# Unread TensorE products placed in its waits, and the shared up products moved ahead of the router's logits, in a two-layer attention and expert kernel

### What is the reference?

```
x = x + _L0_xattn_ref(_layernorm(x), ctx, pos, pos, Wq, Wkv, Wout, bout)   # 32 heads of 8, rotary
x = x + _L0_ffn_ref(_layernorm(x), router_weight, e_bias, w_up, w_down, shared_up, shared_down)
x = x + _L1_xattn_ref(_layernorm(x), ctx, ...)                             # 16 heads of 16, normed heads
x = x + _L1_ffn_ref(_layernorm(x), gate_w, shared_gate_w, w13, w2, se_gate_up_w, se_down_w)
```

```
# L0 attention
q = rope((x @ Wq).reshape(b, n, 32, 8));  k, v = split(ctx @ Wkv);  k = rope(k)
w = softmax(einsum('bqhd,bkhd->bhqk', q, k) / sqrt(8));  return (w @ v) @ Wout + bout

# L0 experts: 16 experts of 128, top 2 within the 2 best of 4 groups, and a shared one of 512
scores = sigmoid(x @ router_weight.T);  topk_indices = _get_topk_indices(scores, e_bias)
routed = sum over experts of (relu(x @ w_up) ** 2 * combine) @ w_down
return routed + relu(x @ shared_up) ** 2 @ shared_down

# L1 experts: 60 experts of 176, top 4 of a softmax, and a gated shared one of 704
```

### What does the change do?

A helper `keep_running(nc, m, bank, count)` issues `count` f32 products of the identity with the identity (256 columns) into a bank that nobody reads. It adds 76 of them: 16 and 8 and 3 in `prep_l0`, 8 and 4 ahead of the first attention's pairs, 9 at the end of each attention, 5 and 7 at the start of the two routings. In the first routing `transpose_and_project` gets a callback: the first two `hidden` stand between the turned tiles and the logits, and with them go ScalarE's two Relus (ahead of the Sigmoid), three small loads on SP (behind the first two shared experts' weights), the values (one step later), and GpSimd's mask columns of `v1` (one tile behind each of eight routed units instead of all ahead of the shared experts).

```diff
--- before.py
+++ after.py
@@ -189,6 +189,12 @@
 def transposed_copy(nc, m, i, bank, dst):
     return nc.scalar.copy(dst[:, :, i * P:(i + 1) * P],
                           m.ps[:, bank, 0:D].rearrange("p (c t) -> p c t", c=KD))
+
+
+def keep_running(nc, m, bank, count):
+
+    for _ in range(count):
+        nc.tensor.matmul(m.ps[:, bank, 0:2 * P], m.ident[:], bcast(m.ident[:], 1, 2), start=True, stop=True)
 
 
 def matmul_tile(nc, out, xT, i, w, bias=None, ones=None):
@@ -295,6 +301,9 @@
         pe.wait_ge(ld_ctx, 16)
         pe.wait_ge(ld_wkv, 16)
         for i in range(NT):
+            if i == 2:
+                pe.wait_ge(ld_const, 32)
+                keep_running(nc, m, 4, 16)
             if i >= 2:
                 pe.wait_ge(v_copied, i - 1)
                 pe.wait_ge(rot_ready, i - 1)
@@ -303,7 +312,6 @@
                                        wkv[:, side * D:(side + 1) * D], start=True, stop=True)
             ins.then_inc(kv_ps, 1)
         pe.wait_ge(v_copied, NT)
-        pe.wait_ge(ld_const, 32)
         pe.wait_ge(ld_wq, 16)
         for i in range(NT + 1):
             if i == 3:
@@ -320,9 +328,12 @@
             if i >= 1:
                 t = i - 1
                 pe.wait_ge(xt_ready, t + 1)
+                if t == 2:
+                    keep_running(nc, m, 2, 8)
                 if t >= 2:
                     pe.wait_ge(rot_ready, NT + t - 1)
                 matmul_tile(nc, ps[:, 4 + t % 2, 0:D], m.xT, t, wq).then_inc(q_ps, 1)
+        keep_running(nc, m, 2, 3)
         for s in Q_SPLITS[2:4]:
             split_tensor(nc, pe, m, s, rot_done, rest_ready).then_inc(split_ps, 1)
 
@@ -710,6 +721,8 @@
                     pe.wait_ge(out_used, i)
                 matmul_tile(nc, ps[:, out_bank(i) + 1, 0:D], m.xT, i, ow).then_inc(out_ps, 1)
 
+            if lay is L0:
+                keep_running(nc, m, 2, 8)
             for n in range(AHEAD * UP):
                 if lay is L0 and n == 2:
                     pe.wait_ge(m.rest_ready, len(SPLITS))
@@ -722,6 +735,8 @@
                 if n == UP:
                     if late is not None:
                         pe.wait_ge(late.cent, 2)
+                    if lay is L0:
+                        keep_running(nc, m, 6, 4)
                     transposed_maxima(0)
                 if late is not None and n == UP:
                     pe.wait_ge(negT_ready, 1)
@@ -744,16 +759,20 @@
                         transposed_maxima(n // UP + 1)
                 if n >= LAG and (n - LAG + 1) % (CT // 2) == 0 and n - LAG < PAIRS:
                     values((n - LAG + 1) // (CT // 2) - 1)
+                if n >= PAIRS:
+                    keep_running(nc, m, 2, 1)
                 if turn_at(n) is not None:
                     token_sums(turn_at(n))
                 if 0 < n - OUT <= NT - 2:
                     projected(n - OUT - 1)
                 if 0 <= n - OUT < NT - 2:
                     transposed(n - OUT)
+            keep_running(nc, m, 2, 3)
             for i in (NT - 2, NT - 1):
                 transposed(i)
             for i in (NT - 2, NT - 1):
                 projected(i)
+            keep_running(nc, m, 2, 3)
 
         @block.vector
         def _(dve):
@@ -960,10 +979,11 @@
         @block.sync
         def _(sp):
             sp.dma_start(rw[:], io["L0_router_T"].rearrange("(c p) n -> p c n", p=P)).then_inc(ld, 16)
-            sp.dma_start(bias[:], io["L0_ffn_e_bias"].partition_broadcast(P)).then_inc(ld, 16)
-            sp.dma_start(iota[:], io["iota"][0:E0].partition_broadcast(P)).then_inc(ld, 16)
-            sp.dma_start(later[:], io["later"].partition_broadcast(P)).then_inc(ld, 16)
             for e in range(SH0):
+                if e == 2:
+                    sp.dma_start(bias[:], io["L0_ffn_e_bias"].partition_broadcast(P)).then_inc(ld, 16)
+                    sp.dma_start(iota[:], io["iota"][0:E0].partition_broadcast(P)).then_inc(ld, 16)
+                    sp.dma_start(later[:], io["later"].partition_broadcast(P)).then_inc(ld, 16)
                 sp.dma_start(sup[:, e, :, :].rearrange("p c n -> p (c n)"), io["L0_w"][E0 + e, :, 0:KD * I0]
                              ).then_inc(s_loaded[e], 16)
                 sp.dma_start(sdown[:, e, :], io["L0_w"][E0 + e, :, KD * I0:KD * I0 + D]).then_inc(s_loaded[e], 16)
@@ -990,8 +1010,6 @@
 
         @block.tensor
         def _(pe):
-            transpose_and_project(nc, pe, m, xn_ready, xt_ps, xt_ready, rw, E0, logit_ps, 6, ld, 64)
-
             def hidden(n):
                 half, e = n // SH0, n % SH0
                 pe.wait_ge(s_loaded[e], 32)
@@ -1023,12 +1041,16 @@
                     ins = nc.tensor.matmul(ps[:, 7, D:2 * D], ctxT_dca[:, i // 2, :], vw[:, 1, :], start=True, stop=True)
                 ins.then_inc(v_ps, 1)
 
-            hidden(0)
+            keep_running(nc, m, 2, 5)
+            transpose_and_project(nc, pe, m, xn_ready, xt_ps, xt_ready, rw, E0, logit_ps, 6, ld, 64,
+                                  lambda: (hidden(0), hidden(1)))
             for n in range(2 * SH0):
-                if n + 1 < 2 * SH0:
+                if 1 < n + 1 < 2 * SH0:
                     hidden(n + 1)
                 outputs(n)
-                values(n)
+                if n >= 1:
+                    values(n - 1)
+            values(NT - 1)
 
             def routed_hidden(n):
                 pe.wait_ge(m.f0_loaded[n % WSLOTS], 16 * (n // WSLOTS + 1))
@@ -1111,12 +1133,13 @@
             nc.gpsimd.tensor_copy(ctxT_dca[:, :, P - DCA:P], tail).then_inc(ctx_step, 1)
             pool.wait_ge(ctx_step, 2)
             nc.gpsimd.memset(tail, 0.0).then_inc(ctx_ready, 1)
-            pool.wait_ge(k_small, 3 * 16)
-            for i in range(NT):
+
+            def masked_columns(i):
+                if i == 0:
+                    pool.wait_ge(k_small, 3 * 16)
                 for a in range(2):
                     col = (a + 1) * (hd + 1) - 1
-                    ins = nc.gpsimd.tensor_copy(m.v1[:, i, :, col], pmask[:, i % 2, a:a + 1].broadcast_to([P, H]))
-            ins.then_inc(v_set, 1)
+                    nc.gpsimd.tensor_copy(m.v1[:, i, :, col], pmask[:, i % 2, a:a + 1].broadcast_to([P, H]))
 
             def add_half(half):
                 for t in range(4):
@@ -1140,6 +1163,8 @@
                     pool.wait_ge(e_down_ps, 4 * (n - 1))
                 nc.gpsimd.tensor_tensor(ehid[:, n % 2, :], erelu[:, n % 2, :], erelu[:, n % 2, :], ALU.mult
                                         ).then_inc(e_hid_done, 1)
+                if n < NT:
+                    masked_columns(n)
 
         @block.scalar
         def _(act):
@@ -1147,6 +1172,15 @@
             for i in range(NT):
                 act.wait_ge(xt_ps, i + 1)
                 transposed_copy(nc, m, i, i % 2, m.xT).then_inc(xt_ready, 1)
+
+            def relued(n):
+                act.wait_ge(up_ps, n + 1)
+                if n >= 2:
+                    act.wait_ge(hid_done, n - 1)
+                nc.scalar.activation(relu[:, n % 2, :], ps[:, n % 2, :], ACT.Relu).then_inc(relu_done, 1)
+
+            relued(0)
+            relued(1)
             act.wait_ge(logit_ps, 1)
             nc.scalar.activation(score[:].rearrange("p i e -> p (i e)"), ps[:, 6, 0:NT * E0], ACT.Sigmoid
                                  ).then_inc(score_ready, 1)
@@ -1166,16 +1200,13 @@
                     nc.scalar.copy(ysh[:, t, :], ps[:, 2 + t, 0:D]).then_inc(y_copied, 1)
 
             for n in range(2 * SH0):
-                act.wait_ge(up_ps, n + 1)
                 if n >= 2:
-                    act.wait_ge(hid_done, n - 1)
-                nc.scalar.activation(relu[:, n % 2, :], ps[:, n % 2, :], ACT.Relu).then_inc(relu_done, 1)
+                    relued(n)
                 if n == SH0:
                     copy_half(0)
-                if n == 0:
-                    act.wait_ge(v_set, 1)
-                else:
-                    copied_values(n - 1)
+                if n >= 2:
+                    copied_values(n - 2)
+            copied_values(NT - 2)
             copy_half(1)
             copied_values(NT - 1)
 
@@ -1398,7 +1429,8 @@
                 v.bn_stats(m.bn[:, 4 + t, :], m.xs[:, 4 + t, :])
 
 
-def transpose_and_project(nc, pe, m, xn_ready, xt_ps, xt_ready, w, n, logit_ps, bank, loaded, count):
+def transpose_and_project(nc, pe, m, xn_ready, xt_ps, xt_ready, w, n, logit_ps, bank, loaded, count,
+                          between):
 
     for i in range(NT):
         pe.wait_ge(xn_ready, i + 1)
@@ -1406,6 +1438,7 @@
             pe.wait_ge(xt_ready, i - 1)
         transpose_tile(nc, m, i % 2, m.xn[:, i, :]).then_inc(xt_ps, 1)
     pe.wait_ge(xt_ready, NT)
+    between()
     pe.wait_ge(loaded, count)
     for i in range(NT):
         ins = matmul_tile(nc, m.ps[:, bank, i * n:(i + 1) * n], m.xT, i, w)
@@ -1909,6 +1942,7 @@
                                        start=(i == 0 and j == 0), stop=(i == NT - 1 and j == TOP1 - 1))
             ins.then_inc(table_ps, 1)
 
+        keep_running(nc, m, 2, 7)
```

4 lines of the change are left out of this document (2 added, 2 removed).

### What does the profiler show before the change?

The page is one execution under the profiler, slowest core; times in us unless marked ns, Lnnn a source line. Parts: engine busy times, 40 slices in busy tenths (PEclk is TensorE's granted clock), DMA queues, the critical chain, the costliest instruction groups (busy, mean ns, idle before and its releaser), DMA issues. The chain is left out here.

```text
span 766.6 us, 12462 instructions
## 1 busy us (share of the span) xinstructions
PE 646.2 (84%) x4224; PEld 388.7 (51%) x4224; DVE 425.9 (56%) x1130; ACT 297.3 (39%) x552; POOL 259.2 (34%) x403
## 2 busy tenths in 40 slices
PE   1657988887799999999569999599999999999750
PEld 1542444444566666676335556365666555555330
DVE  4668788863330767967687564448982222222116
ACT  1332777785323122423036667342214232232110
POOL 5350011111135323313101333302258677777140
PEclk9895899998599999999779999759999999999875
DMA  3086122100600464553914310099001899999907
GB/s 116 1 277 197 45 64 64 45 2 1 175 0 1 127 182 151 166 179 97 240 32 126 85 45 2 12 276 245 4 12 36 236 290 276 271 269 279 266 32 274
DMA packets 82615, 99.59 MB, mean 130 GB/s; under 512 B 11610, under 2 KB 58049, under 8 KB 82547
## 3 DMA queue, kind: packets, MB, share of 16 engines
q1 hardware_dynamic: 74738, 86.53, 39.9%
q0 software_dynamic: 5600, 8.53, 4.3%
q10 hardware_dynamic: 2208, 3.67, 1.3%
HBM read 82.42 MB, written 21.63 MB: 136 GB/s over the span
## 5 line engine op out<-in xcount | busy, mean ns | idle before, releaser
L769 DVE TENSOR_REDUCE l_mx<-ps 128x2 f32<-128x512 f32 (+2 forms) x256 | 125.9, 550 | 46.7 <-PE ps L629 46.4
L857 ACT ACTIVATE l_prob<-ps 128x1024 f32<-128x1024 f32 x96 | 98.4, 1026 | 27.0 <-PE ps L659 26.8
L629 PE MATMUL ps<-l_ks,l_qs 48*128 48x256 bf16 (+1 forms) x384 | 73.1, 305 | 26.4 <-DMA l_qs<-l_q_stacks 13.2
L1392 DVE SCALAR_TENSOR_TENSOR xs<-ps,comb,xs 128x256 f32<-128x256 f32 x128 | 55.8, 482 | 59.5 <-PE ps L1052 59.4
L674 PE MATMUL ps<-l_prob,v 128*9 128x256 f32 (+1 forms) x768 | 71.4, 395 | 1.1 <-ACT l_prob L857 1.1
L2146 POOL DMA_INDIRECT y_rows<-r_sw,row x53 | 53.4, 1008 | 44.3 <-DVE r_sw L2287 33.6
L2280 DVE TENSOR_TENSOR r_hot<-r_hot,ps 128x352 f32<-128x352 f32 (+1 forms) x35 | 15.1, 432 | 95.1 <-ACT r_hot L2255 95.1
L1141 POOL TENSOR_TENSOR r_ehid<-r_erelu 128x512 f32<-128x512 f32 x32 | 35.5, 1109 | 83.6 <-ACT r_erelu L1245 83.5
L1790 POOL DMA_INDIRECT xg<-x_rows,r_empty x53 | 56.2, 1060 | 19.9 <-issue 10.5
L1052 PE MATMUL ps<-f_w,r_ehid 128*128 128x256 f32 x256 | 60.8, 381 | 0.2
L1041 PE MATMUL ps<-xT,f_w 128*128 128x512 f32 x128 | 60.0, 593 | 0.0
(11 more groups left out here) (278 smaller groups left out, 1110.4 us busy)
## 6 DMA issues: line engine op xcount, KB each, us to landing
ew<-in_L_w SPq DMA_DIRECT2D x18, 704.0 KB, 8.1
ew13b<-in_L_w SPq DMA_DIRECT2D x12, 704.0 KB, 10.9
...
```

The costliest lines, as they stand in the source:

```text
L629: ins = nc.tensor.matmul(ps[:, score_bank(n) + k, qt * S:(qt + 1) * S], qs[row:row + R, u % NBUF, col, qt * P:(qt + 1) * P], ks[row:row + ...
L769: ins = nc.vector.reduce_max(mx[:, u % 2, :, s, head], one[:, :, lo:hi], AX_X)
L857: nc.scalar.activation(prob[:, n % PROBS, :, :, :].rearrange("p h k q -> p (h k q)"), ps[:, 2 + 2 * (n % 2):4 + 2 * (n % 2), :].rearrange( ...
L1392: v.scalar_tensor_tensor(m.xs[:, i, :], m.ps[:, 2 + t, 0:D], m.comb[:, i, e:e + 1], m.xs[:, i, :], ALU.mult, ALU.add).then_inc(e_added, 1)
```

### What were the times without the change?

| | |
|---|---|
| three runs | 762.58, 766.83, 770.76 us; median 766.83 |
| profiled execution | 768.52 us, span 766.6 us |
| TensorE busy | 646.2 us (84%) |
| VectorE, ScalarE, GpSimd busy | 425.9 (56%), 297.3 (39%), 259.2 us (34%) |
| mean granted TensorE clock | 0.898 of 2.4 GHz |
| HBM | 82.42 MB read, 21.63 MB written |

### What did the forecast say?

The prediction took TensorE, the busiest engine in one core's chain of stages, to run at half clock in several stretches. Its terms 3.7 + 1.4 + 1.9 + 6.3 - 0.2 + 1.0 = 14.1 us came off the median 766.8: 752.7, range 743 to 763.

### What happened to the run time?

Change in run time: -1.1%.

The changed kernel takes **757.0 us** (median of 4 runs, 753.8 to 758.8), the kernel before in the same session 765.1 (762.6 to 770.8): ratio 0.989, 95% interval 0.984 to 0.993, so 1.1% faster, 8 us. The forecast was 752.7, range 743 to 763. The profiled execution took 758.83 us (span 756.9) against 768.5 (766.6): 9.7 us of span. The unread products are 69, as the list in "The change" adds up to, and not 76: the trace has 138 records of them, two to a product.

A forecast was written before the change was run, and what follows sets the result against it.

The forecast's parts named there:

- the likeliest case: Whole kernel: clock gains in preparation, tail and first routing, a fall in the second routing; 14.1 us, 752.7, chance 0.45.
- rival (3): Whole kernel: only half holds, with preparation 1.5, attention start -0.5, tail 1.9, first routing 4.5; 7.2 us, 760, chance 0.15.
- preparation: Before the first attention: hidden unread products let K/V tiles 2 to 7 run at 2.4 GHz; 3.7 us, between 1.5 and 4.
- first attention's start: Scores and first maxima: 2.7 us if the clock holds, down to -0.5 if it falls; the middle, 1.4, taken.
- its tail: End of the first attention: faster last tiles and last projection, less 0.3 for products sticking out; 1.9 us.
- first routing: Faster turns 1.2, logits 3.5, up products 2.6, less 1.0 for one slow piece; 6.3 us, between 4 and 7.3.
- second attention's tail: End of the second attention: VectorE sets the end, so no gain; one added product loses 0.2 us.
- second routing: Turns gain 0.25, the clock falls before or within the logits that wait for small tables; 1.0 us.
- rivals (2): Both routings and preparation: turns do not hold the clock; gain 10.6 us, 756, chance 0.19.
- The first down products: First routing, shared experts: sign that they, at 215.08 before, would come 13.3 us earlier.
- The first: Rival, whole kernel: the clock holds everywhere, second routing included; gain 21.4 us, 745, chance 0.16.
- The fourth: Rival, whole kernel: identity products neither raise nor hold the clock, run at 0.94 each and outlast the waits; about 795, chance 0.05.

The follow-up runs named there:

- the run of the order alone: The changed kernel without any unread product, only the new order of the first routing; 760.3 us, ratio 0.997 to the kernel before.
- the kernels with halves: The changed kernel with the first routing's logits in two halves, one after each up product: 754.1 us; two further kernels combine this with other edits.
- the masks moved: The kernel before plus all unread products, with GpSimd's mask copies behind its squares in the routed experts; 756.3 us, ratio 0.988.
- the combinations: Changed kernel without first-attention start products, first logits halved, gate weights on their own semaphore: 747.8 us; the same with that start filled by products: 746.2 us.

### Why was the prediction right, and where its sizes were off?

Most of the mechanism was the likeliest case: unread products are free where they fit the wait and keep the clock up in the preparation, the tail and the turns of the first routing, and the second routing falls back. The first attention's start went as in rival (3). The terms against the two profiled executions:

| term | forecast | measured | from |
|---|---|---|---|
| preparation | 3.7 | 3.04 | scores 58.22 to 55.18 |
| first attention's start | 1.4 | -0.23 | last values 183.28 to 180.47, less 3.04 |
| its tail | 1.9 | 1.52 | b 13.59 to 12.07 |
| first routing | 6.3 | 4.84 | last expert products 364.09 to 354.92, less 4.33 |
| second attention's tail | -0.2 | 0.23 | last projection's turns to routing, 9.99 to 9.76 |
| second routing | 1.0 | 1.06 | e 84.7 to 83.7 |
| sum | 14.1 | 10.46 | |

Outside the terms 0.9 us were gained in a wait for loads ahead of the second attention (9.09 to 8.15), 1.4 in that attention, and 3.1 lost in the last stage (f): together -0.8, scatter as the table shows, and 10.46 - 0.76 = 9.7, the difference of the spans. The result lies 4.3 us above the forecast, but the gain is short by more: 14.1 us were forecast from a median of 766.8, and 8.1 were measured, from the 765.1 of four runs. Of the missing 6.0, 3.6 is what the terms were too large, 0.8 is this scatter, and 1.6 is that the profiled execution of before lay further above its median (3.4) than that of the changed kernel (1.8). That the time is inside the range owes something to its width: 20 us wide, it holds rivals (2) and (3) too, and 8.1 us are nearer to the 7.2 of rival (3) than to 14.1. The first down products, the sign that the forecast named, came 11.4 us earlier and not 13.3.

- **Preparation.** The pace of VectorE was taken as 5 x 1.05 = 5.3 us; it was 5.73, since VectorE still waits 0.29 us for TensorE's products at tiles 2, 4 and 6 (the line of tile 2 shows it). Query side 1.4, as forecast. The last 0.3 went into the stack loads ahead of the scores.
- **First attention's start.** The step that failed. I took the middle of 2.7 and -0.5; the trace ends at the lower part, and leaving the products out showed that they are worth nothing. The reason is their place: they stood ahead of the scores and of the turned maxima, while the clock fell in the small gaps between score pairs or, in four profiles of eight, only in the wait at 63 to 66 us, which had no product. With these gaps filled too the stretch gave 2.3 to 2.7 us, the 2.7 of the upper bound.
- **Tail.** Forecast 1.9, measured 1.5. Since the run of the order alone kept the clock there by itself, the 1.5 is what is saved when it falls, and 0.5 is paid when it does not (11.56 against 12.06); with products b was 12.06 or 12.07 in all 12 profiles.
- **First routing.** Turns 1.1 (1.2), logits 3.4 (3.5), up products 2.6 (2.6). What came behind them was mis-sized: 2.2 us were lost in place of 1.0. The fall is 1.7 of it, since it comes behind the thin work nearly always and lasts two pieces. Another 0.8 is lost in the new order even where the clock holds: from the first down product to the routed experts it is 30.1 us in the kernels with halves and 29.3 with the old order and the masks moved. Most of it stands at the end of the shared experts, where the last two products for the second attention's values follow each other, a term that the prediction left at nothing:
```profile
233.45 0.59 PE L1039 MATMUL ps<-r_vw,ctxT_sb 128*128 128x256 f32 x2
234.51 0.70 PE L1039 MATMUL ps<-r_vw,ctxT_sb 128*128 128x256 f32 x2 [0.47 <-ACT v L1191]
```
The routed experts gave 0.3 back. The masks, which I costed at nothing as moved far ahead of their use, were worth about as much as the rest of the new order: 3.2 us in c, against 2.3 for the order of logits and up products, each from one pair of profiles. The row that said so was in the trace of before, a GpSimd waiting for a load until 209.27.
- **Second attention's tail.** VectorE bound it as argued; 9.76 us with the products and in the run of the order alone.
- **Second routing.** As forecast, in the place forecast. The reason given, the wait for `starts`, does not decide it: the combinations had no such wait and fell too.
- **The rule on turns** (second rival, 756). Its consequence as the prediction drew it, a fall during the turns, did not come: the clock was 1.00 from 192 to 196.6 and the four groups of turns took 0.73 to 0.76 us each in both routings of all 12 kernels with products. The number 756 is near the result, for other reasons. Whether turns count less than products is not settled by that. Logits with only turns ahead lost the clock, logits behind products hardly did, and the fall could be a late effect of the turns as well as one of the thin logits; in one profile (masks moved, second routing) it came 0.03 us before the logits began. No run separates the two.
- **The other rivals.** The first is out by the second routing. The third is out by the preparation (3.04 against its 1.5) and the second routing (1.06 against 0), but its -0.5 and 4.5 for the start and the first routing are nearer to the -0.23 and 4.84 measured than my 1.4 and 6.3. The fourth is out by 0.46 us a product.
- **A reading.** The fall that the prediction puts at 187.5 lies at about 186.9 by the same row (0.73 on average over 186 to 188); no term used it.
